# Node scatter, unit bounds and first edge lists made inside the three averaging layers

### Which function is being tuned?

```python
# layer 0, three averaging rounds
deg = jnp.maximum(segment_sum(ones, dst, n), 1.0)
res = tmp = h
for i in range(3):
    tmp = tmp + segment_sum(tmp[src], dst, n) / deg[:, None]
    res = res + tmp / (1.0 + i)
x = layernorm(x + res)
# layer 1: Mobius messages, folded into each node in the order of its edges
def body(out, em):
    m, idx = em
    return out.at[idx].set(mobius_add(out[idx], m)), None
total, _ = scan(body, out0, (mobius_add(x[src], -x[dst]), dst))
x = layernorm(x + mobius_add(x, mobius_scalar_mul(1 / count, total)))
# layer 2: attention by edge type (W, att_vectors, confounder_probs, importance, bias)
x = layernorm(x + segment_sum(msg, dst, n) + x @ W[0] + bias)
# layer 3: edge attributes summed by dst, then a two-layer network
x = layernorm(x + relu(concat([x, segment_sum(edge_attr, dst, n)]) @ W1 + b1) @ W2 + b2)
```

### Which lines change?

The scatter of the records moves to GpSimd's program in layer 0, their read back to SyncE's program there. The bounds (`settle_order`) move to VectorE's program at the start of layer 1, where ScalarE also issues the loads of the attention weights. The first 32 edges of each tile are fetched by GpSimd at the start of layer 2, and VectorE makes their lists (`first_lists`) after the sixteenth tile of that layer. Tiles that no stage uses yet (`ATT`, `O`) hold these results. The list stage keeps the further turns, those for windows beyond the first, and all stores; features are gathered after the turns, and the weights are prepared ahead of the norms.

```diff
+        def place_nodes(pool):
+            for t in range(NTILE):
+                pool.indirect_dma_start(node_tab, bass.IndirectOffsetOnAxis(ap=pos[:, t:t + 1], axis=0),
+                                        rec[:, t, :], None).then_inc(placed, 16)
+        def settle_order(s, dve):
+            s.link(dve.tensor_copy(nodef[:], node[:]))
...
+            s.link(dve.tensor_scalar(ctl[:, VB:VB + NGRP], ctl[:, WB:WB + NGRP], -1, None, ALU.add))
+            s.link(dve.tensor_tensor(end0, nodef[:, :, 0], nodef[:, :, 1], ALU.add))
+            s.link(dve.tensor_scalar(start0, nodef[:, :, 0], float(E), None, ALU.min))
+            s.link(dve.tensor_copy(start_i, start0))
+        def fetch_first_edges(pool):
+            for t in range(NTILE):
+                pool.indirect_dma_start(windows0[:, t, :], None, flat(edge_pad),
+                                        bass.IndirectOffsetOnAxis(ap=start_i[:, t:t + 1], axis=0)).then_inc(windows, 16)
+        def first_lists(s, dve):
+            dve.wait_ge(windows, 16 * NTILE)
+            each = [P, NTILE, W]
+            s.link(dve.tensor_tensor(valid0, iota_w[:].unsqueeze(1).to_broadcast(each), start0.unsqueeze(2).to_broadcast(each),
+                                     ALU.add))
+            s.link(dve.tensor_tensor(valid0, valid0, end0.unsqueeze(2).to_broadcast(each), ALU.is_lt))
+            s.link(dve.scalar_tensor_tensor(out=typed0, in0=windows0, scalar=float(-N * T), in1=valid0,
+                                            op0=ALU.add, op1=ALU.mult))
+            for g in range(NGRP):
+                s.go(dve.tensor_scalar(pt0[:, g], typed0[:, cols(g), :].rearrange("p k w -> p w k"), float(N * T), None,
+                                       ALU.add))
+            s.need(s.n)
+            s.link(dve.tensor_scalar(pn0, pt0, T.bit_length() - 1, None, ALU.arith_shift_right))
...
+                                if t == NTILE // 2:
+                                    sp.wait_ge(placed, 16 * NTILE)
+                                    sp.dma_start(node[:], node_tab.rearrange("(t p) c -> p t c", p=P)).then_inc(read_back, 16)
...
+                        if layer == 1:
+                            dve.memset(A2, 0.0).then_inc(zeroed, 1)
+                            settle_order(s, dve)
...
+                            if layer == 2 and i == 3 * G:
+                                first_lists(s, dve)
...
+                        if layer == 0:
+                            place_nodes(pool)
+                        if layer == 2:
+                            fetch_first_edges(pool)
...
-                        with eng.Fori(0, wn[g]) as w:
-                            body(g, w, first + w, ub[g])
-                        if after:
-                            after(g)
-                        first = first + wn[g]
+                        with eng.If(0 < more[g]):
+                            with eng.Fori(0, more[g]) as w:
+                                body(g, w, first + w, ub[g])
+                        first = first + more[g]
...
-                    each_turn(pool, body, after=own_features)
-                    pool.wait_ge(features, 16 * NTILE)
+                    each_turn(pool, body)
+                    for t in range(NTILE):
+                        pool.indirect_dma_start(X[:, t, :], None, x1_tab,
+                                                bass.IndirectOffsetOnAxis(ap=node[:, t, 2:3], axis=0)
+                                                ).then_inc(features[t // G], 16)
...
+                    each_turn(dve, body)
+                    weights_prepared()
+                    for g in range(NGRP):
+                        norms(g)
...
+                    for g in range(NGRP):
+                        if g:
+                            sp.wait_ge(written, 32 * turns + 32 * g)
+                            sp.sem_inc(marker, 1)
+                        write(bass.ds(ub[g], UPW), pn0[:, g].rearrange("p (u r) k -> p u (r k)", r=RB),
+                              pt0[:, g].rearrange("p (u r) k -> p u (r k)", r=RB))
```

More of the change, by code:

```diff
@@ L1 @@
+import math
 from contextlib import ExitStack
@@ L174, in build_program @@
         base_col = sb("base_col", [NBLK, 1])
+        imp = sb("imp", [P, T])
+        bias = sb("bias", [P, D])
         hot16 = sb("hot16", [P, NTILE, P // BLK, CHUNKS, BLK], BF16)
-        UB, WB, FB, LONE, BB, CB, OV, OR, MB, TB, PB = 0, 8, 16, 22, 24, 32, 50, 51, 40, 53, 58
+        UB, WB, FB, LONE, BB, CB, OV, OR, MB, TB, PB, VB = 0, 8, 16, 22, 24, 32, 50, 51, 40, 53, 58, 64
         def bounds(eng, at, n, lo, hi):
@@ L192, in build_program, with room_in @@
         reach = sb("reach", [NBLK, NWINB], F32, l0)
+        pos = sb("pos", [P, NTILE], I32, l0)
+        rec = sb("rec", [P, NTILE, 4], I32, l0)
+        onesc = sb("onesc", [1, NGRP], F32, l0)
+        cf = sb("cf", [1, 64], F32, l0)
+        ci = sb("ci", [1, 64], I32, l0)
+        def room_in(a, first, shape, dt=F32):
+            size = math.prod(shape)
+            flat_row = a[:].rearrange("p t d -> p (t d)")[:, first:first + size]
+            names = "abcd"[:len(shape)]
+            flat_row = flat_row.bitcast(dt) if dt is not F32 else flat_row
+            if len(shape) == 1:
+                return flat_row
+            return flat_row.rearrange(f"p ({' '.join(names)}) -> p {' '.join(names)}",
+                                      **{n: size_of for n, size_of in zip(names[1:], shape[1:])})
+        windows0 = room_in(ATT, 0, [NTILE, W], I32)
+        valid0 = room_in(ATT, NTILE * W, [NTILE, W])
+        typed0 = room_in(ATT, 2 * NTILE * W, [NTILE, W])
+        Wt = room_in(ATT, 3 * NTILE * W, [T, D])
+        A2 = room_in(ATT, 3 * NTILE * W + T * D, [2, H, K])
+        conf_row = room_in(ATT, 3 * NTILE * W + T * D + 2 * HK, [K])
+        pn0 = room_in(O, 0, [NGRP, W, G], I32)
+        pt0 = room_in(O, NTILE * W, [NGRP, W, G], I32)
+        start0 = room_in(O, 2 * NTILE * W, [NTILE])
+        end0 = room_in(O, 2 * NTILE * W + NTILE, [NTILE])
+        start_i = room_in(O, 2 * NTILE * W + 2 * NTILE, [NTILE], I32)
         with ExitStack() as c0:
@@ L434, in _ @@
                         s.link(dve.tensor_copy(tots[:], pre_ps[:, 32:32 + NTILE]))
-                        s.link(dve.tensor_tensor_scan(incl[:], onesc[:], tots[:], 0.0, ALU.mult, ALU.add))
+                        s.link(dve.tensor_tensor_scan(incl[:], many_ones[:], tots[:], 0.0, ALU.mult, ALU.add))
                         s.link(dve.tensor_tensor(incl[:], incl[:], tots[:], ALU.subtract))
@@ L510, in _ @@
[L510 to L516, removed]
@@ L528, in _ @@
[L528 to L535, removed]
@@ L546, in _ @@
                             sp.dma_start(edges_of[:], starts.rearrange("(o q) j -> o q j", o=1)).then_inc(windows_in, 16)
-                        sp.wait_ge(placed, 16 * NTILE)
-                        sp.dma_start(node[:], node_tab.rearrange("(t p) c -> p t c", p=P)).then_inc(read_back, 16)
-                        sp.wait_ge(read_back, 16)
+        placed, windows = gather_sem("placed"), gather_sem("windows")
+        def place_nodes(pool):
+            for t in range(NTILE):
+                pool.indirect_dma_start(node_tab, bass.IndirectOffsetOnAxis(ap=pos[:, t:t + 1], axis=0),
+                                        rec[:, t, :], None).then_inc(placed, 16)
@@ new lines, in settle_order @@
+        def settle_order(s, dve):
+            s.link(dve.tensor_copy(nodef[:], node[:]))
+            s.link(dve.tensor_scalar(rdeg[:], nodef[:, :, 1], 1.0, None, ALU.max))
+            s.link(dve.reciprocal(rdeg[:], rdeg[:]))
+            s.link(dve.tensor_scalar(real[:], nodef[:, :, 2], float(N), None, ALU.is_lt))
+            high_of = node[0:1, 0:NTILE:G, 1]
+            highest = ci[:, 8:8 + NGRP]
+            s.link(dve.tensor_scalar(highest, high_of, RB - 1, None, ALU.add))
+            s.link(dve.tensor_scalar(highest, highest, RB.bit_length() - 1, None, ALU.arith_shift_right))
+            s.link(dve.tensor_scalar(highest, highest, 1, None, ALU.max))
+            whole, lone = ci[:, 16:17], ci[:, 17:18]
+            s.link(dve.tensor_scalar(whole, node[0:1, 1:2, 1], RB - 1, None, ALU.add))
+            s.link(dve.tensor_scalar(whole, whole, RB.bit_length() - 1, None, ALU.arith_shift_right))
+            s.link(dve.tensor_scalar(whole, whole, 1, None, ALU.max))
+            s.link(dve.tensor_tensor(lone, ci[:, 8:9], whole, ALU.subtract))
+            s.link(dve.tensor_scalar(lone, lone, 1, None, ALU.max))
+            s.link(dve.tensor_tensor(ci[:, 8:9], whole, lone, ALU.add))
+            s.link(dve.tensor_copy(ctl[:, LONE:LONE + 1], lone))
+            s.link(dve.tensor_scalar(ctl[:, WB:WB + NGRP], highest, UPW - 1, None, ALU.add))
+            s.link(dve.tensor_scalar(ctl[:, WB:WB + NGRP], ctl[:, WB:WB + NGRP], UPW.bit_length() - 1, None,
+                                     ALU.arith_shift_right))
+            s.link(dve.tensor_copy(cf[:, 0:NGRP], highest))
```

(106 more changed lines are left out.)

105 lines of the change are left out of this document (12 added, 93 removed).

### What did one profiled run look like?

One profiled execution on the slowest core, in us unless ns is written; L12 is line 12 of the kernel. 1 busy time (PEld: TensorE's weight loads), 2 busy tenths in 40 slices (PEclk: granted clock), 3 DMA queues, 4 the chain that ended last, 5 costly groups with the idle time before them and its releaser, 6 DMA issues. The chain is left out here.

```text
span 2710.7 us, 25976 instructions
## 1 busy us (share of the span) xinstructions
PE 876.5 (32%) x4761; PEld 522.5 (19%) x4761; DVE 1727.5 (64%) x5910; ACT 596.6 (22%) x2043; POOL 1304.2 (48%) x1361
## 2 busy tenths in 40 slices
PE   1203888899850002011111250330011322222235
PEld 0101333355530001010111240220000211111114
DVE  7855989844542257474756788745466675766565
ACT  1321323300000134343534532001111111111102
POOL 2021111134007577777777720147757656775703
PEclk9855888899975555555555575675556666666667
DMA  1001111143623233333345750234445547554720
GB/s 39 0 1 34 67 68 73 64 153 127 204 92 40 59 71 100 76 88 88 88 82 85 118 134 6 74 110 122 99 117 160 145 146 131 159 164 143 136 66 25
DMA packets 212910, 254.54 MB, mean 94 GB/s; under 512 B 86865, under 2 KB 172184, under 8 KB 212748
## 3 DMA queue, kind: packets, MB, share of 16 engines
q0 software_dynamic: 45808, 85.38, 16.3%
q1 hardware_dynamic: 141372, 128.19, 15.6%
q10 hardware_dynamic: 25568, 39.33, 3.9%
HBM read 180.81 MB, written 72.01 MB: 93 GB/s over the span
## 5 line engine op out<-in xcount | busy, mean ns | idle before, releaser
L1365 POOL DMA_INDIRECT rank_rows<-m_tab,half_slots x492 | 531.4, 1080 | 233.5 <-issue 171.7
L1210 POOL DMA_INDIRECT pair<-t_tab,slot x492 | 508.5, 1034 | 238.0 <-issue 153.9
L704 PE MATMUL sum_ps<-split,adj 128*128 128x384 bf16 x1875 | 346.9, 351 | 22.3 <-DVEq L715 12.1
L1232 PE MATMUL acc<-wrow,ident 128*128 128x512 f32 x192 | 142.6, 835 | 624.3 <-DVEq L2211 624.3
L1379 PE MATMUL acc<-attr_rows,hot 128*32 128x128 f32 x1000 | 132.8, 374 | 593.1 <-ACT hot L1388 591.7
L1447 DVE TENSOR_TENSOR dot_prod<-rank_rows,X 128x640 f32<-128x640 f32 (+1 forms) x108 | 76.4, 761 | 259.6 <-DMA rank_rows<-m_tab,half_slots 238.5
L704 PEld LDWEIGHTS sum_ps<-split,adj 128*128 128x128 bf16 x1875 | 196.7, 105 | 169.7 <-issue 63.8
L1379 PEld LDWEIGHTS acc<-attr_rows,hot 128*32 128x32 f32 x1000 | 109.0, 152 | 616.8 <-ACT hot L1388 598.4
L1401 ACT ACTIVATE dot_prod<-dot_prod 128x128 f32<-128x128 f32 x492 | 144.3, 295 | 347.1 <-DVE dot_prod L1447 347.1
L939 DVE TENSOR_SCALAR key_hot<-iota_k,edge_col 128x275 bf16<-128x275 f16 x600 | 180.5, 301 | 0.0
L723 POOL CAST split<-X 128x128 bf16<-128x128 f32 x50 | 19.9, 399 | 331.4 <-DVEq L716 331.4
(11 more groups left out here) (366 smaller groups left out, 2258.5 us busy)
## 6 DMA issues: line engine op xcount, KB each, us to landing
adj<-adj_tab SPq DMA_DIRECT2D x42, 800.0 KB, 4.3
attr_rows<-in_edge_attr_dram SPq DMA_DIRECT2D x100, 320.0 KB, 3.9
kept_rows<-keep ACTq DMA_DIRECT2D x50, 640.0 KB
kept<-kept_rows SPq DMA_DIRECT2D x48, 640.0 KB, 4.5
adj_tab<-adj SPq DMA_DIRECT2D x25, 800.0 KB, 3.3
rank_rows<-m_tab,half_slots POOLq DMA_INDIRECT x492
pair<-t_tab,slot POOLq DMA_INDIRECT x492
kept_scores<-small ACTq DMA_DIRECT2D x50, 40.0 KB
```

Of the source, the lines that this page charges most:

```text
L704: mm = pe.matmul(out, lhs[:, h, :], split[:, h].rearrange("p a d -> p (a d)"), start=h == 0, stop=h == NTILE - 1)
L1210: pool.indirect_dma_start(rows[q][:, k, :], None, table, bass.IndirectOffsetOnAxis(ap=slot[q][:, k:k + 1], axis=0)).then_inc(rows_in[q], 16)
L1232: pe.matmul(acc[:, 0:4 * P].rearrange("p (k d) -> p k d", k=4), ident[:], rows[:, 0:4, 0:D], start=start, stop=False, skip_group_check=True)
L1365: pool.indirect_dma_start(rows[q][:, k, :], None, m_tab, bass.IndirectOffsetOnAxis(ap=slot[q // 2][:, k // G, at_k:at_k + 1], axis=0)).the ...
```

### How long did it take before?

| | before |
|---|---|
| time, median of 3 runs | 2704.51 us |
| profiled execution | 2712.57 us |
| its span in the profile | 2710.7 us |
| TensorE busy | 876.5 us, 32% |
| VectorE busy | 1727.5 us, 64% |
| GpSimd busy | 1304.2 us, 48% |
| mean granted TensorE clock | 0.663 of full speed |

### Did it help?

Change in run time: -2.7%.

The changed kernel takes 2633.27 us (median; 2631.45 to 2635.10) against 2705.95 us for the kernel before in the same comparison: 72.7 us less, ratio 0.9729 with a 95% interval of 0.9717 to 0.9742, which is 69.8 to 76.6 us. The prediction was 2628 us, within 2614 to 2646.

What follows compares the result with a forecast made beforehand. The prediction took two stretches, scatter and list stage, to be paced by one engine chain while TensorE idles. Gains 43 + 36 less 3 given back make 76 us: 2704.5 - 76 = 2628 us, range 2614 to 2646.

Steps and rivals of the forecast that it cites:

- The list stage: From 808.2 to 894.4 us: 30 of 55 GpSimd launches remain, list stores end the stage at 858; gain 36 us.
- The scatter of the node records: After the ranking: 25 stores leave, 3.4 us of VectorE's 9.4 us chain stays, next stage at about 180; gain 43 us.
- The weights' tail: End of the list stage: preparing the attention weights moves off the end; no size of its own, within the 36 us.
- What the moved work costs: Layers 0 to 2: scatter could slow VectorE a few microseconds in layer 0, the rest hidden; 3 us given back.
- the unit bounds: Layer 1: some 7 us of bounds on VectorE hidden, as two sum buffers let TensorE run about 9 us ahead.
- the first lists: Layer 2: making the lists takes about 6 us, hidden like the bounds in layer 1.
- the base: Whole kernel: the time before the change from which the forecast subtracted its gain, 2704.5 us.
- The way to slower: Layers 1 and 2: VectorE work keeps clock at 0.50, matmuls 321 ns, adding 190 us, 2818 us; slower chance 0.03.

Runs made afterwards that it cites:

- shifted copies: Tiles behind the unit bounds moved: kernel before by 32 bytes, 2703.75 us against 2704.40; changed kernel to 64 bytes beyond the kernel before, 2633.02 us.
- the scatter's part alone: Changed kernel with only scatter, read back and bounds beside the layers, list stage as in the kernel before: 2672.15 us against 2704.26, ratio 0.9879.

### Why was the prediction right, and which of its terms were not?

**The cause.** The kernel went from 2705.95 to 2633.27 us because two rows of GpSimd launches, for which the other engines had to wait, now run beside the three averaging layers. In the kernel before, GpSimd's 25 indirect stores of node records and a chain of small VectorE operations ran alone for 47 us after the ranking; with both beside the layers the next stage opens at 180.8 us instead of 224.2, 43.4 us sooner. The list stage, from its first offset to the next stage, shrank from 86.3 to 51.0 us, 35.3 us, as 25 of its 55 launches went beside the third layer. With only the node stores, their read back and the bounds beside the layers the kernel took 2672.2 us instead of 2704.3; with only the first edge windows, their lists and the weight loads there, 2670.6. With the 25 fetches of first windows and their lists put back into the list stage it took 2655.3.

**The scatter of the node records: forecast 43 us off the path, 43.4 in the trace.** Right: the estimate that only 3.4 us of VectorE's 9.4 us chain stay came out, as the operations that stay run from 176.8 to 180.3 us.

**The list stage: forecast 36 us, measured 35.3.** Right, with its mechanism: 25 launches fewer on GpSimd, then the chain of list stores as the new limit. In the kernel before, GpSimd's 55 launches filled 809.4 to 883.3 us with one pause of 4.07 us, so they, and not the round trips between fetch and store, held the stage. The forecast had the stores end at 858 in the time of the kernel before, 814 after the shift of 44; the next stage began at 814.85. That this fits so closely is in part luck: the forecast had six pairs of stores at about 6 us each, but the second pair left 9.5 us after the first (773.85 and 783.38), and the other five took 5.5 us on the mean. With the 25 fetches put back, but no round trip between fetch and store, the stage grew by 21.6 us. It grew by less than 25 launches at 1.26 us, 31.6 us, because they could start in 7.9 us that stood idle before, and the stores behind them took 2.1 us less. The rows of the two kernels agree: from the first launch's start to the last one's end GpSimd took 73.9 us before and 37.5 after, 36.4 less, of which 25 launches are 31.6 and the pause 4.1; what follows the last launch grew by 1.1 us.

**The weights' tail.** The forecast lists the preparation of the attention weights among what leaves the end of the list stage. With the weights prepared last again the next stage still began at 814.78, and one execution took 2631.92 us: its place is worth nothing that the times show. By the rows it cost 1.6 us there, as the stores ended 1.6 us sooner in that execution and VectorE came last.

**What the moved work costs: forecast 3 us in layer 0 and none in layers 1 and 2; measured 4.9 us in layers 1 and 2 and none that shows in layer 0.** This step failed in its places. The scatter beside layer 0 cost neither VectorE nor GpSimd time that shows. Windows of the same 33 us of layer 0, the kernel before (244 to 277) and the changed kernel (200 to 233), with the columns length, busy PE, PEld, DVE, ACT, POOL, clock, DMA, GB/s:

```profile
244.00:277.00 33.00, 25.88 (x98) 8.34 (x99) 26.98 (x147) 9.91 (x22) 0.00 (x0) 0.60 0.12 51
```

```profile
200.00:233.00 33.00, 25.41 (x98) 8.12 (x99) 27.12 (x146) 9.90 (x22) 24.44 (x25) 0.60 0.16 53
```

GpSimd is busy for 24.44 us more, VectorE does one operation less in 33 us, and a store's launch takes 973 ns (971 alone). The Trainium skill, "SBUF — State Buffer", section "SBUF: two separate sides", warns that a DMA issued by GpSimd can starve while VectorE holds the pair of ports that both share, in its example 620 ns becoming about 3100. The trace does not show that here; whether these VectorE operations hold the pair, no run here shows. The forecast hid the unit bounds behind two sum buffers in layer 1, and TensorE does not wait for them: they run from 514.2 to 520.8 us, while TensorE works on without a pause. (The stretch of 68 us that the forecast read for layer 1 also holds the first tiles of layer 2; in layer 1 alone VectorE was busy 10.6 of 20 us, not 32.1 of 68, which changes nothing here.) But the pause of TensorE between layers 0 and 1 grew from 5.0 to 7.0 us, in every kernel with the scatter and the bounds moved; why is not shown. And the first lists were not hidden, where the forecast put their cost at nothing: TensorE waits 2.3 us more for VectorE in layer 2 (14.4 or 14.5 us instead of 12.1) in three of the four traces with the lists there; in the fourth, the changed kernel's own, the clock was 0.86 in that stretch and the wait does not show. VectorE's work behind each group of tiles already makes TensorE wait up to 3.0 us there, and the lists come one tile behind such a group. With the fetches and lists back in the list stage, layers 1 and 2 took 243.8 us; with them beside layer 2, 246.7; with neither lists nor bounds there, 241.8 (the latter two in copies whose tiles lie 32 bytes further), all at a mean granted clock of 0.96: 4.9 us in all.

**The sum.** 43.4 + 35.3 - 4.9 = 73.8 us by the rows, and 72.7 (69.8 to 76.6) by the times. The prediction had 76. Of the 5.3 us between 2628 and 2633.3, 1.4 are the base (2704.5 against 2705.95), 1.9 the moved work above the 3 us given back, 0.7 the list stage; the rest lies within the interval of the times.

**The way to slower.** The forecast's way to a slower kernel was that VectorE's new work keeps TensorE's clock at 0.50 through layers 1 and 2. The mean granted clock there was 0.94 in the changed kernel, as in the kernel before, and 0.96 in the shifted copies of both.

**What stays open.** The pair of traces showed the message stage 79.5 us sooner, more than the times. A second trace of the kernel before, with its tiles 32 bytes further, had layers 1 and 2 at 241.8 us instead of 247.6, with shorter stretches at the lower clock; against it the message stage starts 74.0 us sooner, or 75.7 in the shifted copy of the changed kernel. So some 5 us of the 79.5 belong to one profiled execution. The addresses are not the cause: the shifted copies took 2703.75 against 2704.40 and 2633.02 against 2633.27. With the scatter's part alone the kernel gained 32 us by the times (27 to 38), though its trace opens the stage behind the ranking 43.5 us sooner. Against the second trace its list stage starts 37.8 us sooner: 2.0 us went into the longer pause between layers 0 and 1, and 3.1 into a stretch of layer 2 at a clock of 0.86. Whether such a stretch comes with the change or by chance of one execution, single traces can't tell. The other 5.7 us between 37.8 and 32 were not settled.

### What carries over to other kernels?

A stretch in which one engine issues a row of small DMAs, with all others waiting, can be priced as a whole from the trace: launches times their pitch, plus the round trip. It is worth that time if an earlier or later stage leaves the engine idle, less the dependent part that must stay and less what the work costs in its new place (here 3.5 and 4.9 us). After such a move look for the chain that ends the stage next (here the stores, 7 us behind the last norm): shortening the old end further gains nothing beyond that chain. And where one engine already waits for another at certain tiles, more work on that other engine is not hidden there, however idle it is on average: in layer 2 of the kernel before VectorE was busy 57% of the time (28.6 of 50 us, 685 to 735), and the lists still cost 2.3 us of waiting.

### What did the runs show of the hardware?

An indirect DMA of 128 rows on GpSimd cost 0.95 to 0.98 us of the engine (medians) and 0.3 us until the next started, whether a row was 16 bytes (node records, 973 ns), 128 bytes (edge windows, 953 ns) or 512 bytes (features, 955 ns). At these sizes the launches count for GpSimd's time, not the bytes.

Layers 1 and 2 of the kernel before took 247.6 us in one execution and 241.8 in an execution of its copy with shifted addresses, with a granted clock of 0.86 and 1.00 in the same 25 us of layer 2 and 18 matmuls fewer in the slower stretch, at the same busy time of TensorE. The Trainium skill, "TensorE: Matmul & The Clock Gate", Part 1, calls the clock's warm-up variable from run to run. The two traces differ from run to run as well, but inside layer 2, where the clock had already been at 1.00. A single pair of traces is therefore no measure for the last 5 us; compare the times as well, and the stages with and without such a stretch apart.
